# The queries' fold with the key weights: 128 zero-padded rows against two 64-row halves

**Profile.** One profiled execution on the slowest core, in us unless ns is written; L12 is line 12 of the kernel. 1 busy time (PEld: TensorE's weight loads), 2 busy tenths in 40 slices (PEclk: granted clock), 3 DMA queues, 4 the chain that ended last, 5 costly groups with the idle time before them and its releaser, 6 DMA issues.

```text
span 353.4 us, 15984 instructions; the slowest of 8 cores (350.1 to 353.4 us)
## 1 busy us (share of the span) xinstructions
PE 315.1 (89%) x5596; PEld 247.5 (70%) x5596; DVE 260.6 (74%) x916; ACT 207.4 (59%) x520; POOL 146.2 (41%) x346
## 2 busy tenths in 40 slices
PE   0878978799999999999999999999989999999661
PEld 0654755478978667568979776777966877788650
DVE  6367889977688987847598988777598696856324
ACT  3557798668867866656556775655347654451101
POOL 3744636968396422444446443343135102212002
PEclk9989999989999999999999999999999999999555
DMA  7989836444232000121111100000000000000001
GB/s 177 270 181 293 197 72 176 116 126 103 89 96 72 28 5 2 35 62 50 48 50 49 52 5 6 3 5 6 5 7 5 5 3 3 5 4 4 3 2 62
DMA packets 8594, 21.88 MB, mean 62 GB/s; under 512 B 1474, under 2 KB 2626, under 8 KB 8516
## 3 DMA queue, kind: packets, MB, share of 16 engines
q1 hardware_dynamic: 8516, 20.86, 21.6%
HBM read 19.80 MB, written 0.52 MB: 58 GB/s over the span
## 4 chain that ended last, share of the span: by engine, by line
PE 69%; DVE 11%; issue 9%; POOL 4%; ACT 3%; DMA 2%; DVEq 1%; POOLq 0%; SPq 0%; ACTq 0%
PE p_gates L740 7%; PE p_v L563 6%; PE p_v L565 5%; PE p_v L564 5%; PE p_gates L757 5%; PE p_wide L563 4%; PE p_wide L565 4%; PE p_wide L564 4%; PE p_embed L563 4%; PE p_embed L565 4%; PE p_embed L564 4%; PE p_attn L563 3%; DMA xf<-in_x 2%; PE p_attn L565 2%; PE p_attn L564 2%
## 5 line engine op out<-in xcount | busy, mean ns | idle before, releaser
L493 POOL TENSOR_TENSOR xs_lo<-xf,xs_hi 128x256 f16<-128x256 f32 x96 | 64.0, 690 | 32.2 <-ACT xs_hi L813 32.1
L563 PE MATMUL p_embed<-tokw_hi,xs_hi 128*128 128x256 f16 x168 | 47.7, 284 | 10.0 <-POOL xs_lo L493 9.9
L830 ACT ACTIVATE vn_hi<-p_v 128x512 f16<-128x512 f32 x64 | 38.1, 595 | 24.5 <-PE p_v L565 23.8
L919 DVE SCALAR_TENSOR_TENSOR vn_lo<-p_v,vn_hi 128x512 f16<-128x512 f32 x64 | 43.4, 685 | 9.3 <-ACT vn_hi L830 8.5
L563 PE MATMUL p_v<-vw_hi,zt_hi 128*128 128x512 f16 x128 | 48.7, 380 | 0.9 <-DVE vn_lo L919 0.9
L564 PE MATMUL p_v<-vw_lo,zt_hi 128*128 128x512 f16 x128 | 48.6, 380 | 0.0
L565 PE MATMUL p_v<-vw_hi,zt_lo 128*128 128x512 f16 x128 | 48.5, 379 | 0.0
L565 PE MATMUL p_embed<-tokw_hi,xs_lo 128*128 128x256 f16 x168 | 47.7, 284 | 0.0
L564 PE MATMUL p_embed<-tokw_lo,xs_hi 128*128 128x256 f16 x168 | 47.6, 284 | 0.0
L740 PEld LDWEIGHTS p_gates<-state_halves,recw_lo 128*128 128x128 f16 x768 | 32.1, 97 | 13.5 <-issue 9.7
L740 PE MATMUL p_gates<-state_halves,recw_lo 128*128 128x8 f16 x768 | 34.4, 167 | 7.5 <-DVE state_halves L1080 7.2
(11 more groups left out here) (158 smaller groups left out, 1096.6 us busy)
## 6 DMA issues: line engine op xcount, KB each, us to landing
xf<-in_x SPq DMA_DIRECT2D x32, 384.0 KB, 3.9
stage<-in_v_w SPq DMA_DIRECT2D x2, 512.0 KB, 7.6
hown<-h SPq DMA_DIRECT2D x64, 8.0 KB
stage<-in_q_w SPq DMA_DIRECT2D x2, 512.0 KB, 6.2
stage<-in_k_w SPq DMA_DIRECT2D x2, 512.0 KB, 9.0
stage<-in_out_w SPq DMA_DIRECT2D x2, 512.0 KB, 12.4
stage<-in_ffn_w SPq DMA_DIRECT2D x2, 512.0 KB, 8.7
stage<-in_rec_w SPq DMA_DIRECT2D x2, 512.0 KB, 7.2
```

Source lines behind the costliest of these rows:

```text
L493: pool.tensor_tensor(xs[1][:, p % XS, cut], xf[:, p % XB, cut], xs[0][:, p % XS, cut], ALU.subtract).then_inc(x_lo, 1)
L563: pe.matmul(o, sh, mh, start=start, stop=False, skip_group_check=skip)
L830: act.activation(vn[0][:, p % VB, 512 * hf:512 * hf + 512], p_v[hf][:, :], ACT.Relu).then_inc(v_hi[hf], 1)
L919: return dve.scalar_tensor_tensor(out=o, in0=src, scalar=scale, in1=hi, op0=op, op1=ALU.subtract)
```

**Timings so far.**

| what | us |
|---|---|
| median of 3 runs | 355.61 (354.34 to 355.70) |
| profiled execution, its own time | 354.94 |
| its span, slowest core | 353.4 |
| spans of the 8 cores | 350.1 to 353.4 |
| TensorE busy (matmuls) | 315.1 (89%) |
| VectorE busy | 260.6 (74%) |
| ScalarE busy | 207.4 (59%) |
| GpSimd busy | 146.2 (41%) |

**Reference program.**

```python
h = tok(x)                                            # (64, 64, 256)
qkv = einsum('bnd,ed->bne', layernorm(h), W_qkv)       # 16 heads of 64
dots = einsum('bhid,bhjd->bhij', q, k) * d ** -0.5
thresh = top_k(dots, 6)[0][..., -1:]
attn = softmax(where(dots >= thresh, dots, -max))
h = h + einsum('bne,de->bnd', merge(attn @ relu(v)), W_out) + b_out
# then a scan over the 64 images, on the layer norm of h:
ft, it = sigmoid(xt @ wf.T + c @ uf.T + bf), sigmoid(xt @ wi.T + c @ ui.T + bi)
c = ft * c + it * tanh(xt @ wc.T + c @ uc.T + bc)
h = h + tanh(x @ wo.T + c_final @ uo.T + bo)
```

**Modification.**

`query` is two calls per group, each with its own half of the eight head pairs and its own bank; `qd` holds the queries once, without zeros. `fold` takes for each head its 64 rows of the weights and of the queries, in turn the lower and the upper head, each into its own wide bank: 96 matmuls of 64 columns for each group of four pairs in place of 48 of 128. There are still four evictions of 512 elements per group behind the folds. The order of the loads and of the steps on all engines is new.

```diff
-QP = 4
-QROWS = QP * 2 * OWN
+Q_GROUPS = (4,) * 8
+Q_FIRST = tuple(sum(Q_GROUPS[:q]) for q in range(len(Q_GROUPS)))
+Q_ROWS = tuple(2 * OWN * n for n in Q_GROUPS)
+QROWS = max(Q_ROWS)
+FOLDS = tuple([(k, j, 512 // n) for k in range(2) for j in range(0, 8, 512 // n)] for n in Q_ROWS)
...
-LOADS = ("x0 tok0 tok1 x1 x2 x3 tokb x4 v0 v1 own0 own1 q0 own2 x5 q1 small k0 k1 x6 x7 out0 out1 own3 own4 ffn0 x8 "
+LOADS = ("x0 x1 tok0 tok1 tokb v0 x2 x3 v1 x4 x5 own0 q0 x6 own1 q1 own2 k0 k1 x7 out0 x8 own3 out1 ffn0 own4 x9 x10 "
...
+def folds_through(q, c, u):
+    return sum(2 * len(FOLDS[n]) for n in range(q)) + 2 * c + u + 1
...
-        qd = halves("qd", [P, HP, 2, QROWS])
-        qk = halves("qk", [P, 2, KD, 2 * QP, P])
+        qd = halves("qd", [P, HP, QROWS])
+        qk = halves("qk", [P, 2, KD, 2 * max(Q_GROUPS), P])
...
             def fold(q, c):
-                pe.wait_ge(query_lo, q + 1)
+                k, first, pairs = FOLDS[q][c]
+                rows = Q_ROWS[q]
+                pe.wait_ge(query_lo, QUERIES * (q + 1))
                 if q == 0:
                     pe.wait_ge(w_lo, weight_count("k1"))
-                take("fold", q, c)
-                k, j0 = c // 2, HP // 2 * (c % 2)
-                for j in range(HP // 2):
-                    last = mm3(wide(("fold", q, c))[:, j * P:(j + 1) * P],
-                               part(kw, lambda t: t[:, j0 + j, k * P:(k + 1) * P]),
-                               part(qd, lambda t: t[:, j0 + j, :, :].rearrange("p h r -> p (h r)")), True, True)
-                last.then_inc(fold_done, 1)
+                for u in range(2):
+                    take("fold", q, c, u)
+                for j in range(pairs):
+                    for n, (w, m) in enumerate(((0, 0), (0, 1), (1, 0))):
+                        for u in range(2):
+                            head = slice(HD * u, HD * u + HD)
+                            last = pe.matmul(wide(("fold", q, c, u))[:, j * rows:(j + 1) * rows],
+                                             kw[w][head, first + j, k * P:(k + 1) * P], qd[m][head, first + j, 0:rows],
+                                             start=n == 0, stop=n == 2)
+                            if n == 2 and j == pairs - 1:
+                                last.then_inc(fold_done, 1)
...
-            def query(q):
-                act.wait_ge(query_done, q + 1)
-                for u in range(2):
-                    r = slice(64 * u, 64 * u + 64)
-                    last = act.activation(qd[0][r, :, u, :], wide(("query", q))[r, :].rearrange("p (j t) -> p j t", j=HP),
-                                          ACT.Copy, scale=1 / SW)
-                last.then_inc(query_hi, 1)
+            def query(q, n):
+                act.wait_ge(query_done, QUERIES * q + n + 1)
+                act.activation(query_place(qd[0], q, n), queried(q, n), ACT.Copy, scale=1 / SW).then_inc(query_hi, 1)
...
-            for t in (*qd, *pd):
+            for t in pd:
                 dve.memset(t[:].rearrange("p a b c -> p (a b c)").bitcast(F32), 0.0)
```

More of the change, by code:

```diff
@@ L70, with query_group @@
 WEIGHTS = ("tok0", "tok1", "v0", "v1", "q0", "q1", "k0", "k1", "out0", "out1", "ffn0", "ffn1", "rec0", "rec1")
-LOADS = ("x0 tok0 tok1 x1 x2 x3 tokb x4 v0 v1 own0 own1 q0 own2 x5 q1 small k0 k1 x6 x7 out0 out1 own3 own4 ffn0 x8 "
[3 rows of a table removed]
+LOADS = ("x0 x1 tok0 tok1 tokb v0 x2 x3 v1 x4 x5 own0 q0 x6 own1 q1 own2 k0 k1 x7 out0 x8 own3 out1 ffn0 own4 x9 x10 "
[3 rows of a table added]
 def group_of(pair):
     return max(r for r in range(NR) if FIRST_OF[r] <= pair)
+def query_group(pair):
+    return max(q for q in range(len(Q_GROUPS)) if Q_FIRST[q] <= pair)
+def folds_through(q, c, u):
+    return sum(2 * len(FOLDS[n]) for n in range(q)) + 2 * c + u + 1
 def gates_of(pair):
@@ L260 @@
          "project": "w", "outx": "w", "state_out": "w"}
-FILLS = [step if step[0] == "fold" else step[:2] for step in SCHEDULE["pe"]
-         if not (step[0] in ("query", "project") and step[2] > 0)]
+FILLS = [fill for step in SCHEDULE["pe"] for fill in (
+    [(*step, 0), (*step, 1)] if step[0] == "fold" else [step] if step[0] == "query" else
+    [] if step[0] == "project" and step[2] > 0 else [step[:2]])]
 USES = {bank: [step for step in FILLS if BANKS.get(step[0]) == bank] for bank in "taw"}
@@ L428, in read_out @@
             return {"turn": (turn_lo, n + 1), "turn_own": (own_lo, n + 1), "turnp": (pt_lo, n + 1),
-                    "score": (raw_ok, n + 1), "attend": (att_read, n + 1), "query": (query_lo, n + 1),
-                    "fold": (fold_lo, KD * 2 * n + step[-1] + 1 if kind == "fold" else 0),
+                    "score": (raw_ok, n + 1), "attend": (att_read, n + 1), "query": (query_lo, QUERIES * n + step[-1] + 1),
+                    "fold": (fold_lo, folds_through(*step[1:]) if kind == "fold" else 0),
                     "project": (project_read, n + 1), "lay": (laid_read, n + 1), "outx": (outx_read, n + 1)}[kind]
@@ L610, in query @@
             def query(q, n):
+                s, rows = Q_FIRST[q] % ZB, Q_ROWS[q]
                 if n == 0:
-                    pe.wait_ge(turn_lo, (QP * q + QP - 1) // 2 + 1)
+                    pe.wait_ge(turn_lo, (Q_FIRST[q] + Q_GROUPS[q]) // 2)
                     if q == 0:
                         pe.wait_ge(w_lo, weight_count("q1"))
-                    take("query", q)
-                s = QP * q % ZB
-                for j in range(HP // QUERIES * n, HP // QUERIES * (n + 1)):
+                take("query", q, n)
@@ L618, in query @@
+                for j in range(HP // QUERIES):
                     for k in range(KD):
-                        last = mm3(wide(("query", q))[:, j * QROWS:(j + 1) * QROWS],
-                                   part(qw, lambda t: t[:, k, j * P:(j + 1) * P]),
-                                   part(zt, lambda t: t[:, k, s:s + QP, :].rearrange(
+                        last = mm3(wide(("query", q, n))[:, j * rows:(j + 1) * rows],
+                                   part(qw, lambda t: t[:, k, (HP // QUERIES * n + j) * P:(HP // QUERIES * n + j + 1) * P]),
+                                   part(zt, lambda t: t[:, k, s:s + Q_GROUPS[q], :].rearrange(
@@ L622, in query @@
                                        "p s (i t) -> p (s i) t", t=TOKENS)[:, :, 0:OWN]), k == 0, k == KD - 1)
-                if n == QUERIES - 1:
-                    last.then_inc(query_done, 1)
+                last.then_inc(query_done, 1)
             def fold(q, c):
-                pe.wait_ge(query_lo, q + 1)
+                k, first, pairs = FOLDS[q][c]
+                rows = Q_ROWS[q]
+                pe.wait_ge(query_lo, QUERIES * (q + 1))
                 if q == 0:
                     pe.wait_ge(w_lo, weight_count("k1"))
-                take("fold", q, c)
@@ L639, in score @@
             def score(p):
-                q, image0 = p // QP, 2 * (p % QP)
-                pe.wait_ge(fold_lo, 2 * KD * (q + 1))
+                q = query_group(p)
+                image0 = 2 * (p - Q_FIRST[q])
+                pe.wait_ge(fold_lo, folds_through(q, len(FOLDS[q]) - 1, 1))
                 pe.wait_ge(turn_lo, p // 2 + 1)
@@ L779, in _, with folded, fold_place, queried @@
                 parts[kind](*which)
-        def folded(q, c):
-            return wide(("fold", q, c))[:, :].rearrange("p (h i t) -> p h i t", h=HEADS // 2, t=OWN)
-        def fold_place(t, q, c):
-            at = c % 2 * P // 2
-            return t[:, q % 2, c // 2, :, at:at + P // 2].rearrange("p i (h t) -> p h i t", t=OWN)
+        def folded(q, c, u):
+            return wide(("fold", q, c, u))[:, :].rearrange("p (j i t) -> p j i t", i=2 * Q_GROUPS[q], t=OWN)
+        def fold_place(t, q, c, u):
+            k, first, pairs = FOLDS[q][c]
+            return t[:, q % 2, k, 0:2 * Q_GROUPS[q], :].rearrange("p i (j u t) -> p j u i t", u=2, t=OWN)[:, first:first + pairs, u, :, :]
+        def queried(q, n):
+            return wide(("query", q, n))[:, 0:HP // QUERIES * Q_ROWS[q]].rearrange("p (j t) -> p j t", t=Q_ROWS[q])
+        def query_place(t, q, n):
+            return t[:, HP // QUERIES * n:HP // QUERIES * (n + 1), 0:Q_ROWS[q]]
         turned = p_turn[:, :].rearrange("p (k t) -> p k t", k=KD)
@@ L830, in values, with fold @@
                 act.activation(vn[0][:, p % VB, 512 * hf:512 * hf + 512], p_v[hf][:, :], ACT.Relu).then_inc(v_hi[hf], 1)
-            def query(q):
-                act.wait_ge(query_done, q + 1)
-                for u in range(2):
-                    r = slice(64 * u, 64 * u + 64)
-                    last = act.activation(qd[0][r, :, u, :], wide(("query", q))[r, :].rearrange("p (j t) -> p j t", j=HP),
-                                          ACT.Copy, scale=1 / SW)
-                last.then_inc(query_hi, 1)
-            def fold(q, c):
-                act.wait_ge(fold_done, 2 * KD * q + c + 1)
-                act.activation(fold_place(qk[0], q, c), folded(q, c), ACT.Copy).then_inc(fold_hi, 1)
+            def query(q, n):
```

(21 more changed lines are left out.)

**Estimate beforehand.** The prediction took TensorE to bound the kernel where the change acts. From 355.6 us it took 2.2 us for the fold and 1.5 us for shorter waits early on, giving 351.9 us, with a range of 344.5 to 359.5.

**Outcome.** The edit hardly moved the run time (-0.48%).

The changed kernel takes 353.0 us (median of 13 runs) where the kernel before takes 354.8 us in the same rounds: a ratio of 0.9952, 95% interval 0.9937 to 0.9967, so 1.7 us or 0.48% faster. In some executions of any of these kernels the cores of one die are granted a lower clock and it takes 3 to 8% longer; ratios and intervals leave these out. Its profiled execution took 353.6 us, with a span of 352.0 us on the slowest core.

What follows compares the result with a forecast made beforehand.

Steps and rivals of the forecast that it cites:

- the likeliest class: Outcome for the whole kernel: faster by over 0.5%, chance 0.60; within 0.5% had 0.18 and slower 0.22.
- The rate of the narrow matmuls: In the fold on TensorE: 768 new matmuls at a 25 ns floor take 19.2 us, not 21.4, gaining 2.2 us.
- nearly one for one: From 84 us on: time taken off TensorE comes off the end almost fully, until the recurrence is alone in the tail.
- both wide banks taken at once: At each fold: a cost against the gain, set at nothing on balance together with the first token weight's later load.
- the late first weight: At the start: first token weight loaded behind the second tile of x, set at nothing on balance with the banks.
- The evictions: Queries' evictions on ScalarE and VectorE: 0.2 us less each, 3 to 4 us per engine; shorter early fold waits, 1.5 us.
- The way to the other side: In the fold: 768 loads on 64 rows at 40 ns make 30.7 us, 9 us more, ending at 363 us; slower 0.22.

**Why the prediction was right, and which steps of it were wrong.**

The forecast was 351.9 us against a measured 353.0, and a gain of 3.7 us where 1.7 us came. The direction held, and the time lies well inside the range of 344.5 to 359.5 us. The gain of 0.48% lies just under the 0.5% that the likeliest class asked for. Two steps failed, and they worked against each other: the fold gave TensorE four times the time that was counted, and a third of it reached the end. That the sum comes within 1.1 us is in good part luck.

**The rate of the narrow matmuls was mis-sized.** The prediction took 25 ns as the least that one weight load with its matmul costs, because 24 matmuls of 32 columns took 0.60 us, and so counted 2.2 us for the fold. It named half of that per matmul, a gain of some 11 us, and did not count on it. The trace after shows a pair of matmuls on different halves of the rows every 29 ns, which is 14.5 ns for each. With an exit of 0.12 us a fold call takes 0.81 us where the same products took 1.34 us, and the fold frees 8.5 us of TensorE. With the two heads' matmuls in separate blocks, so that neighbours use the same rows, they took 27 ns each and the kernel 359.3 us. The Trainium skill, page "TensorE: Matmul & The Clock Gate", section "Part 3: Packing small matmuls — row/col tiling", says that matmuls on distinct row groups run concurrently and start some 4 ns apart; the trace agrees for at least three pairs in four, with starts 3 or 4 ns apart; in the others they are 9 to 20 ns apart.

**TensorE's time did not come off one for one.** The prediction read 29.76 busy of 30.00 us on the slowest core of the kernel before as "nearly one for one"; the other seven cores were busy for 29.14 to 29.32 us of the same stretch. With the wide fold put back under the new order of steps the kernel took 356.3 us, 0.8% or 2.8 us more than the changed one (2.0 to 3.6 by the intervals): of 8.5 us freed, a third reached the end. On the median core it was nearly half, 4.1 us: the slowest core lies 2.1 us above the median one with the narrow fold and 1.1 us with the wide one.

The main cause of the small outcome is this. Between 105 and 300 us TensorE's idle time rose from 10.7 us with the wide fold to 16.1 us with the narrow one, in the same order of steps. Worked out once more and sorted by what ends the gap, the rise is 4.2 us, and most of it is not waiting for other engines: 1.1 us lie ahead of instructions that wait for a semaphore, 1.1 us are the exit behind the fold calls (already counted in their 0.81 us), and 2.0 us lie ahead of instructions that wait for nothing, 1.3 of them in a few stops of up to 1.1 us. In the view of waits the largest row of that stretch on the slowest core is such a stop; the next is for VectorE's result:

```profile
PE p_wide L583 <- issue: 1.0, 1, 1.0
PE p_v L581 <- DVE vn_lo L943: 0.6, 2, 0.4
```

The kernel with the two heads in separate blocks shows the same from the other side. It has the changed kernel's order and number of matmuls, its fold calls take 1.40 us each, 9.4 us more in all, and it took 6.3 us longer in two executions: there two thirds of TensorE's time reached the end. But it took 3 us more than the kernel with the wide fold, whose calls are only 1.0 us shorter in all. So of the 8.5 us some 2 us are eaten by what the narrow form costs beside its calls, and why it does stays open. A part of the rest becomes waits for ScalarE, VectorE and the recurrence's state. These take over when still more is taken off: with one of the fold's three products alone TensorE was spared 7.5 us more, the kernel came down by some 3 us, and the waits for semaphores between 105 and 300 us rose by 4.6 us.

**The two banks are a large cost, which the new order hides.** The prediction set "both wide banks taken at once" and the late first weight at nothing on balance. In the sum this was near: with the old form of the fold the rest of the change is 1.1 us slower than the kernel before. But the term alone is not small. The new fold in the old order took 363.7 us, 8.8 us more than the kernel before, with 6.6 us of waits on the slowest core for the first call's results to leave both banks, and with the clock at half for stretches behind them. Moving the second fold call a few steps later in four of the eight groups brought it to 359.5 us, with 1.8 us of such waits. In the changed kernel five to ten steps stand between the two calls of a group (two in the first group), and the wait is gone. How much of the 8.8 us is waiting and how much the clock was not taken apart.

**The late first weight was rightly set at nothing.** In the changed kernel TensorE's first matmul came 1.2 us later in the median core. With the weight's loads first again it came at 8.9 us and not at 10.8 us, the recurrence's first step stayed at 102.9 us, and the kernel took 353.9 us, the same within the noise. So the start is not what that step waits for. The fold's time does count ahead of it: with the wide fold in the new order the step came at 104.3 us, and with the two heads in separate blocks at 104.9 us.

**The evictions were sized well, and what they bring is not shown.** 0.2 us each was forecast; 0.21 us on ScalarE and 0.27 us on VectorE were measured, 3.5 us and 4.4 us in all. The 1.5 us booked for them early on can't be seen: the recurrence's first step came at 102.7 us before and at 102.9 us after, and at 104.3 us with everything new but the fold's form. No run put the old evictions back alone, so the term stays untested.

**The way to the other side did not happen.** It had loads on 64 rows fall behind the pace, at 40 ns a matmul. They keep it, at 27 ns one by one and 14.5 ns in pairs. (That way was put at 363 us, outside the range that the prediction gave.)

In all, the fold freed 8.5 us of TensorE where 2.2 us had been booked, a third of it reached the end, and the rest of the change (order, loads, evictions and banks, not taken apart) gave back 1.1 us: -2.8 + 1.1 = -1.7 us. Of the orders tried, the new fold is faster than the kernel before only in the new one.

**What to carry to other kernels.**

A TensorE that is 99% busy in the profile is not a TensorE whose every microsecond is on the path. Between 105 and 300 us the kernel before shows it busy for 191.2 of 195.0 us on the slowest core, where the start times give 10.9 us of idle time. Take the price of a freed microsecond from kernels that add or remove work on that engine and change nothing else, and from more than one: here it was 0.67 from the heads in separate blocks to the narrow fold, 0.4 for the next step down, and 0.33 from the wide to the narrow fold, where the form of the work changed too. Look at the median core beside the slowest one, as a part of a gain can go into their spread. Two products that each need only 64 rows of the array are best issued in alternation on the two halves, each into its own bank (48 matmuls in 0.69 us and not 1.28 us), but plan other work between one such call and the next, because the pair of banks couples it to the eviction of both. A fixed order of steps belongs to the durations it was made for: judge a new form and its order together, and measure each without the other before saying which of them paid.

**What the runs showed that was not expected.**

- Two matmuls of 64 rows and 64 columns with their weight loads started every 29 ns, 14.5 ns each, while on the same rows they took 27 ns and matmuls of 32 columns on all rows 25 ns. The 25 ns are no floor for an instruction as such.
- From the last matmul of a fold on 64 rows to the next instruction on all rows there were 0.12 to 0.14 us, some four times the usual gap.
- One wait of 2.3 us in a dense stretch was followed by 7 us at 1.2 GHz (the clock fell 1.8 us into the wait), in which pairs started every 53 ns. In the same kernel the cores with one such stretch had spans of 355 us and those with four to seven had 358 to 364 us.
- TensorE stopped for up to 1.1 us ahead of a second or third matmul of a product, where no semaphore is waited for. Such stops sum to 1.6 us (median of cores) in the changed kernel and 0.1 us in the one before, and to 0.35 us with the wide fold in the new order. With the heads in separate blocks they sum to some 1.1 us, and with one product of three to 0.5 us. The changed kernel has 768 TensorE instructions more. Whether fetching them is the reason was not tried.
